# First layer's opening reordered with filler matmuls, threshold layer on whole score tiles

## The chip, the cores and the metric

One Trainium2 chip, eight cores. Every core runs the same program on its own batch element (1024 nodes, 64 features); nothing passes between cores. The time is the device time of the slowest core in microseconds (us), as the median of several runs. Engines of a core: PE (TensorE, matmul; PEld is its weight load), DVE (VectorE), ACT (ScalarE), POOL (GpSimd), SP (only issues DMAs here). Each engine works through its own instruction queue in order and waits on semaphores.

## What is computed

Four graph layers over one 1024 x 1024 adjacency, each followed by a residual add and a layernorm. The change touches two of them:

```python
# first layer (hypergraph): H is 1024 x 64 (nodes x edges)
h = x @ W
alpha = softmax(where(H.T > 0, leaky_relu(h @ a_node), -1e9))        # edges x nodes
agg = alpha @ h                                                       # edges x features
beta = sigmoid((h @ a_gn)[None, :] + (agg @ a_ge)[:, None])           # edges x nodes
all_he = elu(beta * h + (1 - beta) * agg)                             # edges x nodes x features
industry = (adj / rowsum(adj)) @ (x @ W_ind)
coefs1 = softmax(where(H > 0, tanh(elu(agg) @ fcW + fcb) @ av, -1e9)) # nodes x edges
g = einsum(coefs1, all_he)                                            # nodes x features
x = layernorm(x + gated mix of industry and g)
# threshold layer
e = leaky_relu(s1[:, None] + s2[None, :], 0.2)                        # 1024 x 1024
x = layernorm(x + elu(softmax(where(adj > 0.5, e, -9e15)) @ x))
```

## The kernel before

Tiles hold 128 partitions; 1024 nodes are eight tiles (NT) or two halves of 512 columns (HALVES). The program runs `first_layer`, `heads` and `output_layer` (the second graph layer), `threshold`, `causal`, one after the other; a stage begins when the one before has finished on all engines. The order of the work on each engine is written out by hand: one function per engine and stage, with semaphores between them.

**The opening of `first_layer`** (up to L662) prepares what the pair loop needs. SP loads `first`, `x`, `HT`, `H`, `xT`, `attention` in this order (L213 to L218). POOL waits for `H` and then issues eight loads of `adjT` and eight of `adj` (L257 to L261). PE computes the node scores, turns them (L335), and takes `rows_of` (h and v = x W_ind, by rows, in `g_ps`, L286) and `hidden_of` (hT, h by columns, in two halves, L291) from `xT`. DVE forms the masked edge logits, ACT their exponential `alphaT`. PE then multiplies `alphaT` with the rows (`agg`, L353). DVE divides by the sum (L632, L634), PE turns the result (`aggT`, L360) and computes a_ge on it (L366); ACT takes the tanh that gives beta (L517), and DVE splits beta into a high and a low part (`beta_lo`, L658). A second branch goes from `aggT` through elu (L640 to L645), fcW (L370), tanh and av (L373) to `coef_rows` (L660). On DVE, between the scores and the division, stand the split of v into high and low parts (L620, L622), the row sums of x and the centring of x (L623, L625), and three small copies of `av` (L628, L630).

**The pair loop** handles the 64 edges as 32 pairs s. PE spreads beta over the features (`spread`, L316) into one of two banks `beta_ps`; DVE makes y(s) from it (L668); ACT takes relu and exp (L527, L531); POOL adds the two (L269, all pairs but the last); PE spreads the coefficients; DVE multiplies (L703, four pairs behind); PE adds the product into `g_ps` by transposing matmuls (`turn`, L322, eleven pairs behind). On the way POOL normalises `coef_rows` (L264), PE transposes them (L392), and the spread of the coefficients starts once their low part is made (L683). `degrees` (L296) are 16 matmuls of a column of ones with `adjT`, eight for each half of the nodes; they stand in PE's queue behind the spreads of pairs 2 (s = 1), 3 (s = 2) and 4 (s = 3). ACT copies the degree row (L540), PE turns it (L400), DVE takes reciprocals (L686, L688), and `sums` (L301) multiply v with `adjT`.

**`keep_busy`** (L76) issues matmuls of ones with ones whose result nobody reads; eight of them run early in this stage (L331).

**`threshold`** works in 16 units u: half u // 8 of the columns of tile u % 8. `scores_of(u)` puts 128 x 512 scores in one of three banks (four transposes and one mask matmul, L1364, L1366), ACT takes leaky relu (`uplift`, L1407), POOL (even u) or DVE (odd u) adds the negated row maximum (L1328), ACT takes exp (L1433), PE multiplies with the values (L1389, two passes). The first eight units are scored ahead of the loop, the others inside it, one behind each product. DVE computes the maxima (L1453) in between. The end is done by halves c: PE turns the result (L1400); DVE divides (`divide`, L1469 to L1473); ACT takes exp while DVE adds max(o, 0) to x (L1479); DVE adds min(exp, 1) (L1483); then the layernorm steps of half 0 and half 1 alternate with `divide` and `finish` in DVE's queue (L1507 to L1516).

Of the kernel before, what the change touches and what calls it, by code (L numbers as in the profile page):

```python
# [136 lines left out]
def first_layer(nc, k, a):  # L137

    with ExitStack() as ctx:
# [44 lines left out]
        gT_ps, ug_ps = beta_ps[0][0:F, :], beta_ps[1]  # L184
        share_ps, d_ps, squares_ps = coef_ps[:, 0:NT], coef_ps[:, 512:512 + NT], coef_ps
# [26 lines left out]
        def _(sp):  # L212
            sp.dma_start(weights[:, :], a["first"]).then_inc(S["first_in"], 16)  # L213
            sp.dma_start(k.x[:, :, :], a["x"].rearrange("p (t c) -> p t c", c=F)).then_inc(S["x_in"], 16)
            sp.dma_start(raw_ht, a["HT"]).then_inc(S["ht_in"], 16)
            sp.dma_start(raw_h[:, :, :], a["H"].rearrange("p (t e) -> p t e", e=EDGES)).then_inc(S["h_in"], 16)
            sp.dma_start(xT, a["xT"]).then_inc(S["xT_in"], 16)
# [24 lines left out]
        def _(pool):  # L242
# [23 lines left out]
            for s in by_pool:  # L266
# [6 lines left out]
                if s == 10:  # L273
                    pool.wait_ge(S["kept_done"], 1)
                    pool.tensor_tensor(rest[:, :], coef[:, :].bitcast(F32), kept[:, :], ALU.subtract).then_inc(S["rest_done"], 1)
            pool.wait_ge(S["share_done"], 1)
# [6 lines left out]
        def _(pe):  # L283
# [55 lines left out]

            pe.wait_ge(S["xT_in"], 16)  # L340
# [6 lines left out]
            hidden_of(1)  # L347
# [6 lines left out]
            last.then_inc(S["agg_f"], 1)  # L354
            pe.wait_ge(S["gn_done"], 1)
# [8 lines left out]

            pe.wait_ge(S["aggT_sb"], 1)
            pe.matmul(small_ps[:, 136:137], aggT[0:F, :, :].rearrange("p a c -> p (a c)"), a_ge, start=True, stop=True).then_inc(S["q_f"], 1)  # L366
            pe.wait_ge(S["attention_in"], 16)
            pe.wait_ge(S["q_done"], 1)
            pe.wait_ge(S["he_done"], 1)
            pe.matmul(small_ps[:, 320:320 + EDGES], fcW[0:64, :], he[:, :], start=True, stop=True).then_inc(S["u_f"], 1)  # L370
            pe.wait_ge(S["tu_done"], 1)
# [5 lines left out]
            pe.wait_ge(S["beta_lo"], 2)  # L377
            spread(beta_ps[0], 0, beta, S["beta_f"])
            pe.wait_ge(S["lg_done"], 1)
            for s in range(PAIRS + 5):  # L380
# [3 lines left out]
                if s == 1:  # L384
                    pe.wait_ge(S["ones_set"], 2)
                    pe.wait_ge(S["adjT_in"], 16 * NT)
                    degrees(0, range(NT))
                if s == 2:
                    pe.wait_ge(S["coef_done"], 1)
                    pe.wait_ge(S["th_done"], 2)  # L390
                    for t in range(NT):
                        last = pe.transpose(coef_ps[0:EDGES, tile(t)], coef_rows[:, t, :], k.ident[:, :])  # L392
                    last.then_inc(S["coefT_f"], 1)
                    degrees(1, range(4))
                if s == 3:
                    degrees(1, range(4, NT)).then_inc(S["deg_f"], 1)
# [93 lines left out]
        def _(act):  # L490
# [16 lines left out]
            for n, ch in enumerate(HALVES):  # L507
                act.wait_ge(S["hT_f"], n + 1)
                act.activation(hT[:, ch], hT_ps[:, ch], ACT.Copy).then_inc(S["hT_sb"], 1)
            act.wait_ge(S["low_done"], 1)  # L510
# [62 lines left out]
        def _(dve):  # L573
# [9 lines left out]
            for half, p in enumerate((slice(0, 64), slice(64, 128))):  # L583
# [35 lines left out]
            dve.wait_ge(S["rows_sb"], 3)  # L619
            dve.tensor_copy(v_hl[:, :, 0, :], rows_ps[:, :, 1, :]).then_inc(S["v_hi"], 1)  # L620
            dve.wait_ge(S["v_hi"], 1)
            dve.tensor_tensor(v_hl[:, :, 1, :], rows_ps[:, :, 1, :], v_hl[:, :, 0, :].bitcast(F32), ALU.subtract).then_inc(S["v_lo"], 1)  # L622
            dve.reduce_sum(total_x[:, :], k.x[:, :, :], axis=AX_X).then_inc(S["summed"], 1)  # L623
            dve.wait_ge(S["summed"], 1)
            dve.scalar_tensor_tensor(out=k.x[:, :, :], in0=total_x[:, :].unsqueeze(2).broadcast_to([128, NT, F]), scalar=-1.0 / F,  # L625
                                     in1=k.x[:, :, :], op0=ALU.mult, op1=ALU.add).then_inc(S["centred"], 1)
            dve.wait_ge(S["attention_in"], 16)
            dve.tensor_copy(av_b[:, :], av.broadcast_to([128, 128])).then_inc(S["av_wide"], 1)  # L628
            for n, half in enumerate((0.5, -0.5)):
                dve.tensor_scalar(half_av[:, n:n + 1], av, half, None, ALU.mult).then_inc(S["av_wide"], 1)  # L630
# [4 lines left out]
                              rden[:, 0:1], None, ALU.mult).then_inc(S["agg_done"], 1)  # L635
            dve.wait_ge(S["aggT_f"], 1)
# [3 lines left out]
            dve.tensor_scalar(low[:, :], aggT[0:F, 0, :], 0.0, None, ALU.min).then_inc(S["low_done"], 1)  # L640
            dve.wait_ge(S["elow_done"], 1)
# [3 lines left out]
            dve.tensor_scalar(he[:, :], low[:, :], -1.0, None, ALU.add).then_inc(S["he_done"], 1)  # L645

# [79 lines left out]
            centred(total_ind, ind_rows[:, :, :], ind_rows[:, :, :], 2)  # L726
            centred(total_g, g_rows, g_part, 3)
# [556 lines left out]
def threshold(nc, k):  # L1284
# [7 lines left out]
    with ExitStack() as ctx:  # L1292
# [14 lines left out]
        elow, joined = (sb(n, [128, 2, 4, F]) for n in ("elow", "joined"))  # L1307
        s1_ps, s2_ps, less_ps, sums = pb("s1_ps", [128, N]), pb("s2_ps", [128, N]), pb("less_ps", [128, N]), pb("sums", [128, N])
        O_ps, sums_ps = sums[0:F + 1, :], s2_ps[:, 896:896 + F + 1]
        z_ps = (s1_ps[:, HALVES[0]], s1_ps[:, HALVES[1]], sums[:, HALVES[1]])  # L1310
        F_ps = [s2_ps[:, 512 * c:512 * c + 4 * (F + 1)].rearrange("p (q f) -> p q f", q=4) for c in range(2)]
        (ones_set, copied, folded, ident_set, s2_product, s2_done, s1_product, s1_done, s2_f, z_f, maxed, z_done, top_done, less_done, less_f,
         less_wide, up_done, t_pool, t_vector, e_done, av_done, lone_done, sums_f, means_done, att_done, f_turned, f_done,
         r_done, o_done, elow_done, join_done, x_done) = (sem(n) for n in (
            "ones_set", "copied", "folded", "ident_set", "s2_product", "s2_done", "s1_product", "s1_done", "s2_f", "z_f", "maxed", "z_done", "top_done",
            "less_done", "less_f", "less_wide", "up_done", "t_pool", "t_vector", "e_done", "av_done", "lone_done",
            "sums_f", "means_done", "att_done", "f_turned", "f_done", "r_done", "o_done", "elow_done", "join_done", "x_done"))
# [3 lines left out]
        by_vector = [u for u in range(UNITS) if u % 2 == 1]  # L1321
        by_pool = [u for u in range(UNITS) if u not in by_vector]

        def add_up(engine, u):
            j, half = u % NT, HALVES[u // NT]
            engine.wait_ge(up_done, u + 1)
# [23 lines left out]
        def _(pe):  # L1350
# [8 lines left out]
            def scores_of(u):  # L1359

                wait(pe, up_done, u - 2)
# [423 lines left out]
```

## Time and profile before

| | us |
|---|---|
| median of 3 runs (slowest core) | 471.86 (471.12 to 472.55) |
| the profiled execution | 471.23 |
| span of its slowest core (6) | 469.5 |
| spans of all cores | 462.3 to 469.5 |

On the slowest core PE is busy 413.4 us (88%), DVE 365.0 (78%), ACT 326.7 (70%), POOL 209.4 (45%). These are averages over five stages with different limits. The first layer takes about 134 us, the second graph layer 257, the threshold layer 42, the last layer 36. "Granted clock" is the share of full speed (2.4 GHz) at which TensorE ran; it has two levels, 1.00 and 0.50.

### The profile page before, as it was taken

To read this page: it belongs to the slowest core of one execution; us is meant where nothing else is said; L and a number is where in the kernel's file an instruction comes from. 1 tells how busy PE (TensorE), PEld (TensorE's weight loads), DVE (VectorE), ACT (ScalarE), POOL (GpSimd) and SP (SyncE) were. 2 spreads that over 40 slices of the span, in tenths; PEclk is the share of its full clock that TensorE was granted. 3 is DMA by queue.
4 is the path that set the end of the run, shared out by engine and by line. 5 is a ranking of instruction groups with operands and counts; after the bars stand their busy time and mean duration, and the time that the engine had idled before them with its cause. 6 is when DMAs were issued, how large, how long until landed. Compare 5 with 4: busy or idle time off the path is not lost. (4 is left out here: it accounts for less than half of the span.)

```text
span 469.5 us, 6424 instructions; the slowest of 8 cores (462.3 to 469.5 us)
## 1 busy us (share of the span) xinstructions
PE 413.4 (88%) x2214; PEld 318.8 (68%) x2216; DVE 365.0 (78%) x587; ACT 326.7 (70%) x514; POOL 209.4 (45%) x176
## 2 busy tenths in 40 slices
PE   6677899989989999999999999999999876794993
PEld 5435667767866787878787878878756665542772
DVE  6766978999758989999898989899756877826312
ACT  4477898999547888788787878788846841782321
POOL 4558889997016044434444434444407004442001
PEclk9767999999969999999999999999999995997898
DMA  5996200000000110110110011011000000000001
GB/s 102 286 195 132 59 2 0 1 0 1 2 0 0 24 23 24 23 24 23 24 23 10 14 25 22 24 23 25 1 1 1 1 0 2 0 1 1 0 0 24
DMA packets 13955, 13.43 MB, mean 29 GB/s; under 512 B 8482, under 2 KB 9698, under 8 KB 13922
## 3 DMA queue, kind: packets, MB, share of 16 engines
q1 hardware_dynamic: 11618, 6.72, 7.0%
q0 software_dynamic: 2304, 6.29, 5.9%
q8 instruction: 18, 0.29, 0.3%
q14 instruction: 15, 0.12, 0.1%
HBM read 14.82 MB, written 0.29 MB: 32 GB/s over the span
## 5 line engine op out<-in xcount | busy, mean ns | idle before, releaser
L1075 DVE TENSOR_TENSOR heads_PTl<-heads_T_ps,heads_PTh 128x512 fp32r<-128x512 f32 x128 | 83.8, 688 | 10.1 <-ACT heads_PTh L970 10.1
L1070 DVE CUSTOM_DVE_ANT_0 heads_neg<-layer_S_ps,program_mask 128x1024 f32<-128x1024 f32 x64 | 77.8, 1220 | 10.0 <-PE layer_S_ps L872 9.3
L970 ACT ACTIVATE heads_PTh<-heads_T_ps 128x512 fp32r<-128x512 f32 x128 | 69.2, 590 | 22.1 <-PE heads_T_ps L884 21.9
L979 ACT ACTIVATE heads_P<-heads_neg,heads_nmax 128x1024 f32<-128x1024 f32 x64 | 74.1, 1157 | 12.8 <-DVE heads_nmax L1070 10.4
L269 POOL TENSOR_TENSOR first_y<-first_y,first_e 128x1024 f32<-128x1024 f32 x31 | 73.6, 2397 | 6.4 <-ACT first_e L531 5.9
L872 PE MATMUL layer_S_ps<-heads_x_cols,heads_y_st 128*128 128x512 f32 x256 | 70.7, 399 | 3.3 <-DVE heads_y_st L1033 2.6
L884 PE MATMUL heads_T_ps<-program_ident,heads_P 128*128 128x128 f32 x512 | 68.4, 274 | 2.0 <-DVE heads_PTl L1075 1.9
L884 PEld LDWEIGHTS heads_T_ps<-program_ident,heads_P 128*128 128x128 f32 x512 | 59.4, 140 | 12.9 <-DVE heads_PTl L1075 4.9
L872 PEld LDWEIGHTS layer_S_ps<-heads_x_cols,heads_y_st 128*128 128x128 f32 x256 | 47.1, 188 | 18.5 <-DVE heads_y_st L1033 5.6
L895 PE MATMUL heads_O_ps<-heads_PTh,heads_x_rows 128*128 128x512 f32 x128 | 56.6, 442 | 0.0
L895 PE MATMUL heads_O_ps<-heads_PTl,heads_x_rows 128*128 128x512 f32 x128 | 50.6, 395 | 0.0
L668 DVE SCALAR_TENSOR_TENSOR first_y<-first_hT,first_agg,first_beta_ps 128x1024 f32<-128x1024 f32 x32 | 40.9, 1277 | 10.2 <-PE first_beta_ps L316 7.1
L527 ACT ACTIVATE first_y<-first_y,first_agg 128x1024 f32<-128x1024 f32 x32 | 36.8, 1150 | 12.4 <-DVE first_y L668 11.6
L1016 POOL TENSOR_TENSOR heads_att_sum<-heads_att,heads_att_below 64x512 f32<-64x512 f32 x14 | 18.0, 1283 | 45.2 <-issue 19.3
L1023 POOL CAST heads_cat_hi<-heads_cat 128x512 fp32r<-128x512 f32 x14 | 8.6, 613 | 64.7 <-ACT heads_cat L994 64.7
L703 DVE TENSOR_TENSOR first_y<-first_y,first_coef_ps 128x1024 f32<-128x1024 f32 x28 | 34.0, 1214 | 1.7 <-PE first_coef_ps L316 1.7
L531 ACT ACTIVATE first_e<-first_y 128x1024 f32<-128x1024 f32 x32 | 34.0, 1062 | 1.0
L322 PE MATMUL first_g_ps<-program_ident,first_y 128*128 128x128 f32 x256 | 32.1, 273 | 0.0
L322 PEld LDWEIGHTS first_g_ps<-program_ident,first_y 128*128 128x128 f32 x256 | 29.4, 141 | 3.5 <-ACT first_ti L551 0.4
L316 PE MATMUL first_coef_ps<-first_coef,first_sel 128*128 128x512 f32 x56 | 20.7, 451 | 7.8 <-DVE first_y L703 5.9
L895 PEld LDWEIGHTS heads_O_ps<-heads_PTh,heads_x_rows 128*128 128x128 f32 x128 | 24.3, 189 | 3.7 <-DVE heads_PTl L1075 0.5
L895 PEld LDWEIGHTS heads_O_ps<-heads_PTl,heads_x_rows 128*128 128x128 f32 x128 | 24.3, 190 | 3.1 <-issue 0.2
(382 smaller groups left out, 779.2 us busy)
## 6 DMA issues: line engine op xcount, KB each, us to landing
program_adjT<-in_adjT_dram POOLq DMA_DIRECT2D x8, 512.0 KB, 10.1
heads_rB<-row_dram SPq DMA_DIRECT2D x14, 256.0 KB, 3.9
program_mask<-in_adj_dram POOLq DMA_DIRECT2D x8, 256.0 KB, 19.7
program_wT<-in_WhT_dram SPq DMA_DIRECT2D x2, 256.0 KB
program_w_twice<-in_L_gnn_Wh_dram SPq DMA_DIRECT2D x2, 256.0 KB
program_x<-in_x_dram SPq DMA_DIRECT2D x1, 256.0 KB, 3.8
first_y<-in_HT_dram SPq DMA_DIRECT2D x1, 256.0 KB, 5.9
first_raw_h<-in_H_dram SPq DMA_DIRECT2D x1, 256.0 KB, 6.2
```

Of the source, the lines that this page charges most:

```text
L269: pool.tensor_tensor(ys, ys, e[s % 4][:, :], ALU.add).then_inc(S["t_pool"], 1)
L322: last = pe.matmul(g_ps[:, tile(t)], y[j % RING][:, tile(t)], k.ident[:, :], is_transpose=True, start=(j == 0 and t == 4 * n), stop=(j == ...
L527: act.activation(ys, ys, ACT.Relu, bias=agg[:, 1, s:s + 1], scale=-1.0).then_inc(S["w_done"], 1)
L531: act.activation(es, ys, ACT.Exp, scale=-1.0).then_inc(S["e_done"], 1)
L668: dve.scalar_tensor_tensor(out=y[s % RING][:, :], in0=hT[:, :], scalar=agg[:, 0, s:s + 1], in1=beta_ps[s % 2][:, :], op0=ALU.subtract, op1 ...
L872: last = pe.matmul(S_ps[r % 2][:, ch], y_st[u % 2][:, tile(i)], x_cols[:, part, ch], start=(part == 0), stop=(part == 1))
L884: last = pe.transpose(t_bank(t_item(c, j))[:, tile(q)], P[c % 2][:, q, tile(j)], k.ident[:, :])
L895: last = pe.matmul(O_ps[:, :], x_rows[:, j, :, :].rearrange("p a c -> p (a c)"), part[v % 4][:, :], start=(j == 0 and part is PTh), stop=( ...
L970: act.activation(PTh[n % 4][:, :], t_bank(t_item(n // 8, n % 8))[:, :], ACT.Copy).then_inc(pt_hi, 1)
L979: act.activation(P[c % 2][:, i % 4, :], neg[i % 2][:, :], ACT.Exp, bias=nmax[:, i % 2, :], scale=-1.0, accum_out=den[c % 2][:, i % 4:i % 4 ...
L1070: dve.tensor_tensor_reduce(neg[i % 2][:, :], S_ps[r % 2][:, :], k.mask[:, i, :], -1.0, 3.0e38, ALU.add, ALU.min, nmax[:, i % 2, :]).then_i ...
L1075: dve.tensor_tensor(PTl[n % 4][:, :], t_bank(t_item(n // 8, n % 8))[:, :], PTh[n % 4][:, :].bitcast(F32), ALU.subtract).then_inc(pt_lo, 1)
```

## The change

In the opening of `first_layer`: `xT` is loaded ahead of `H`; the second half of hT is computed behind `agg` in PE's queue; ACT makes the high part of v (between its two copies of hT), DVE the low part later (between two steps of elu); DVE only sums x, and POOL subtracts the mean after the pair loop; the copies of `av` go behind the division. Thirteen filler matmuls into unused columns (`spare`) stand ahead of five waits of PE: 3 ahead of `xT`, 1, 2 and 3 ahead of the small products, 4 ahead of the first spread, which is now issued by halves. The degrees move one to two pairs later, and to behind the transposes of `coef_rows`.

In `threshold`: scores and leaky relu go by whole tiles of 1024 columns in two buffers, all eight tiles ahead of the loop of products (with the spread of the first maxima behind the sixth). POOL adds ten units instead of eight (0 to 4, then the even ones), DVE six. elu is max(o, 0) + exp(min(o, 0)) - 1, where min is a DVE step of its own ahead of the exp.

```diff
@@ first_layer, SP
             sp.dma_start(raw_ht, a["HT"]).then_inc(S["ht_in"], 16)
+            sp.dma_start(xT, a["xT"]).then_inc(S["xT_in"], 16)
             sp.dma_start(raw_h[:, :, :], ...
-            sp.dma_start(xT, a["xT"]).then_inc(S["xT_in"], 16)
@@ POOL, behind the pair loop
+            pool.wait_ge(S["summed"], 2)
+            pool.tensor_tensor(k.x[:, :, :], k.x[:, :, :], total_x[:, :].unsqueeze(2).broadcast_to([128, NT, F]),
+                               ALU.subtract).then_inc(S["centred"], 1)
             pool.wait_ge(S["share_done"], 1)
@@ PE
+            keep_busy(pe, spare, ones, 3)
             pe.wait_ge(S["xT_in"], 16)
             rows_of(range(4))
...
             hidden_of(0)
-            hidden_of(1)
...
             last.then_inc(S["agg_f"], 1)
+            hidden_of(1)
             pe.wait_ge(S["gn_done"], 1)
...
+            keep_busy(pe, spare, ones, 1)
             pe.wait_ge(S["aggT_sb"], 1)
...
             pe.wait_ge(S["attention_in"], 16)
+            keep_busy(pe, spare, ones, 2)
             pe.wait_ge(S["q_done"], 1)
...
+            keep_busy(pe, spare, ones, 3)
             pe.wait_ge(S["tu_done"], 1)
...
-            pe.wait_ge(S["beta_lo"], 2)
-            spread(beta_ps[0], 0, beta, S["beta_f"])
+            keep_busy(pe, spare, ones, 4)
+            for n, ch in enumerate(HALVES):
+                pe.wait_ge(S["beta_lo"], n + 1)
+                last = pe.matmul(beta_ps[0][:, ch], ...)
             for s in range(PAIRS + 5):
...
-                if s == 1:
-                    pe.wait_ge(S["ones_set"], 2)
-                    pe.wait_ge(S["adjT_in"], 16 * NT)
-                    degrees(0, range(NT))
                 if s == 2:
...
                     last.then_inc(S["coefT_f"], 1)
-                    degrees(1, range(4))
+                    pe.wait_ge(S["ones_set"], 2)
+                    pe.wait_ge(S["v_lo"], 1)
+                    pe.wait_ge(S["adjT_in"], 16 * NT)
+                    degrees(0, range(5))
                 if s == 3:
-                    degrees(1, range(4, NT)).then_inc(S["deg_f"], 1)
+                    degrees(0, range(5, NT))
+                    degrees(1, range(3))
+                if s == 4:
+                    degrees(1, range(3, NT)).then_inc(S["deg_f"], 1)
@@ ACT, behind the first half of hT
+                if n == 0:
+                    act.activation(v_hl[:, :, 0, :], rows_ps[:, :, 1, :], ACT.Copy).then_inc(S["v_hi"], 1)
@@ DVE: removed between the scores and the division: v high, v low, x centred, copies of av
@@ DVE: added behind the division: copies of av; behind "low": v low; behind "he": total_x / F
@@ threshold
-        by_vector = [u for u in range(UNITS) if u % 2 == 1]
+        by_vector = [u for u in range(UNITS) if u >= 4 and u % 2 == 1]
-            engine.wait_ge(up_done, u + 1)
+            engine.wait_ge(up_done, j + 1)
-            for u in range(NT):
-                scores_of(u)
+            for j in range(6):
+                scores_of(j)
             spread(0)
-            scores_of(NT)
+            for j in range(6, NT):
+                scores_of(j)
+            pe.wait_ge(up_done, NT)
...
-                if u < NT - 1:
-                    scores_of(NT + 1 + u)
@@ ACT
+                act.activation(up[:, j, :], z_ps[j % 2][:, :], ACT.Prelu, bias=s2[:, j:j + 1], alpha=SLOPE)
@@ DVE, divide(c) and finish(c)
+                dve.tensor_scalar(low[:, c, :, :], o[c][:, :, 0:F], 0.0, None, ALU.min).then_inc(low_done, 1)
...
+                dve.wait_ge(elow_done, c + 1)
+                dve.scalar_tensor_tensor(out=joined, in0=o, scalar=0.0, in1=elow, op0=ALU.max, op1=ALU.add)
+                dve.scalar_tensor_tensor(out=norm.x[c], in0=joined, scalar=-1.0, in1=norm.x[c], op0=ALU.add, op1=ALU.add)
```

## Rows read from the trace of the kernel before

**Rows 1.** Span and mean granted TensorE clock, core 4.
```profile
core 4: 462.3 us, clock 0.959
```
**Rows 2.** Timeline of POOL, core 6 (start us, us, engine line op out<-in xcount [idle before]).
```profile
28.45 1.04 POOL L264 TENSOR_TENSOR first_coef_rows<-first_coef_rows,first_rweight 128x512 f32<-128x512 f32 x1 [10.63 <-DVE first_rweight L680]
...
47.77 2.43 POOL L269 TENSOR_TENSOR first_y<-first_y,first_e 128x1024 f32<-128x1024 f32 x1
...
82.72 31.31 POOL L269 TENSOR_TENSOR first_y<-first_y,first_e 128x1024 f32<-128x1024 f32 x13 [0.44 <-ACT first_e L531]
119.86 1.05 POOL L277 TENSOR_TENSOR first_straight<-first_rows,first_share 128x512 f32<-128x512 f32 x1 [5.84 <-DVE first_share L707]
```
**Rows 3.** Timeline of POOL, core 4.
```profile
28.25 1.05 POOL L264 TENSOR_TENSOR first_coef_rows<-first_coef_rows,first_rweight 128x512 f32<-128x512 f32 x1 [11.60 <-DVE first_rweight L680]
...
45.75 9.41 POOL L269 TENSOR_TENSOR first_y<-first_y,first_e 128x1024 f32<-128x1024 f32 x4
...
77.83 31.30 POOL L269 TENSOR_TENSOR first_y<-first_y,first_e 128x1024 f32<-128x1024 f32 x13 [0.44 <-ACT first_e L531]
```
**Rows 4.** Timeline of the opening, core 6, all engines.
```profile
9.03 4.56 POOL L259 DMA_DIRECT2D program_adjT<-in_adjT_dram  x8 [6.27 <-DMA first_raw_h<-in_H_dram]
...
10.12 1.16 PE L286 MATMUL first_g_ps<-first_weights,first_y 64*128 64x128 f32 x8 [0.69 <-DMA first_y<-in_xT_dram]
...
12.12 1.88 PE L291 MATMUL first_beta_ps<-first_y,first_weights 64*128 64x512 f32 x4
...
12.81 0.37 ACT L503 ACTIVATE first_rows<-first_g_ps 128x256 f32<-128x256 f32 x1
...
13.93 1.15 PE L353 MATMUL first_beta_ps<-first_rows,first_alphaT 128*64 128x65 f32 x16
...
16.37 0.15 DVE L632 RECIPROCAL first_rden<-first_beta_ps 64x1 f32<-64x1 f32 x1
...
20.58 1.29 DVE L658 TENSOR_TENSOR first_beta<-first_beta_whole,first_beta 64x512 fp32r<-64x512 f32 x2 [0.29 <-ACT first_beta L522]
...
21.90 0.69 DVE L660 TENSOR_TENSOR first_coef_rows<-first_beta_ps,first_mask_ne 128x512 f32<-128x512 f32 x1
...
23.34 1.28 DVE L668 SCALAR_TENSOR_TENSOR first_y<-first_hT,first_agg,first_beta_ps 128x1024 f32<-128x1024 f32 x1 [0.75 <-PE first_beta_ps L316]
```
**Rows 5.** Timeline of the loop's start, core 6 (each engine's own answer).
```profile
28.43 3.57 PE L296 MATMUL first_g_ps<-program_adjT,program_ones 128*1 128x512 f32 x8 [2.53 <-DMA program_adjT<-in_adjT_dram]
...
33.26 1.18 PE L296 MATMUL first_g_ps<-program_adjT,program_ones 128*1 128x512 f32 x4
...
32.67 1.28 DVE L668 SCALAR_TENSOR_TENSOR first_y<-first_hT,first_agg,first_beta_ps 128x1024 f32<-128x1024 f32 x1 [3.15 <-PE first_beta_ps L316]
34.94 1.28 DVE L668 SCALAR_TENSOR_TENSOR first_y<-first_hT,first_agg,first_beta_ps 128x1024 f32<-128x1024 f32 x1 [0.99 <-PE first_beta_ps L316]
...
38.29 1.22 DVE L703 TENSOR_TENSOR first_y<-first_y,first_coef_ps 128x1024 f32<-128x1024 f32 x1 [0.82 <-PE first_coef_ps L316]
...
33.54 1.02 ACT L537 ACTIVATE first_coef<-first_coef_ps 64x1024 fp32r<-64x1024 f32 x1 [1.75 <-PE first_coef_ps L392]
```
**Rows 6.** Stretches of core 6 (first) and core 3: length, busy by engine, PEclk.
```profile
40.00:42.00 2.00, 2.00 (x8) 1.16 (x8) 0.70 (x1) 1.23 (x2) 1.48 (x1) 0.50 0.69 167
...
14.00:16.00 2.00, 2.00 (x3) 0.79 (x3) 1.81 (x4) 0.65 (x2) 2.00 (x5) 0.50 0.96 279
```
**Rows 7.** Timeline of the threshold layer, core 6 (POOL's row from its own answer).
```profile
399.19 1.34 ACT L1407 ACTIVATE threshold_up<-threshold_s_ps,threshold_s 128x512 f32<-128x512 f32 x2
...
403.12 4.96 POOL L1328 TENSOR_TENSOR threshold_P<-threshold_up,threshold_less 128x512 f32<-128x512 f32 x4 [8.28 <-ACT threshold_less L1411]
...
405.20 1.04 PE L1389 MATMUL threshold_sums<-threshold_P,threshold_values 128*65 128x512 f32 x2 [2.34 <-ACT threshold_P L1433]
...
422.82 2.74 PE L1389 MATMUL threshold_sums<-threshold_P,threshold_values 128*65 128x512 f32 x6
...
428.88 0.42 DVE L1483 SCALAR_TENSOR_TENSOR program_x<-threshold_elow,threshold_joined 128x256 f32<-128x256 f32 x1
```

## Prediction before the run

> **What bounds the kernel now.** I read first the spans of the cores. The time is that of the slowest, core 6 with 469.5 us, yet core 4 runs the same program in 462.3 [rows 1]; the reader should see that something differs by core, and that a gain on core 6 counts only as far as the other slow cores share it. Then POOL's timeline in the first layer. On core 6 POOL starts the pair loop's work at 28.45 and ends it at 82.72 + 31.31 = 114.03, 85.6 us later [rows 2]; on core 4 it goes from 28.25 to 109.13, 80.9 us [rows 3]. In the later part POOL runs without gaps, 31.31 / 13 = 2.41 us a pair [rows 2]: POOL sets the pace there, and the 4.7 us between the cores are gaps before that. What follows POOL's last pair is the same work on every core, so the first layer gets shorter by what POOL starts earlier and by what it idles less.
>
> The timeline of the loop's start shows where gaps come from. On core 6 the first eight degree matmuls wait 2.53 us for adjT and run from 28.43 to 32.0; the spread of y(3) stands behind them in PE's queue, and DVE idles 3.15 us [rows 5]. Those eight take 0.45 us each, four later ones 0.3 [rows 5]: TensorE is at half clock first, then at full; the stretch at 40 to 42 shows it at 0.50 again, with PE busy throughout [rows 6]. The opening's timeline shows a serial chain: agg 13.93, reciprocal 16.37, last beta_lo 21.87, y(0) 23.34 [rows 4]. In the threshold layer PE waits 2.34 us ahead of the first product and then hardly at all [rows 7]: PE sets the pace.
>
> **The opening.** Counted on core 6. The first hT half takes half of 1.88 us and ends at 13.06; the last rows copy ends at 13.18 [rows 4], so agg can start near 13.35 instead of 13.93: -0.6. The DVE steps between (split of v, centring, copies) no longer stand ahead of the reciprocal, which follows agg directly at 14.55 instead of 16.37. But PE now has the second hT half (0.94) and four transposes (about 0.5) ahead of the aggT product, which starts near 15.75 instead of 16.95: -1.2. A filler costs at most 0.3 at full clock (1.18 / 4, a matmul of the same width [rows 5]), about 0.24 within a run of them; the single one lies under DVE's copy of aggT. The low part of v (512 columns on DVE, 0.69 as coef_rows [rows 4]) now stands between two steps of elu and costs that branch 0.3; the scaling of total_x costs 0.1. The tanh chain keeps about -0.9. The high part of v costs nothing on ACT, which waits there; if that cover went, it would be 0.6. Two and three fillers stand ahead of the small products: at full clock 0.5 and 0.7 us, inside waits of PE of 0.5 to 0.8. The last beta_lo then ends near 21.05 instead of 21.87. The four fillers (1.0) end before it, and because the first half of the spread has gone ahead, only one matmul follows; y(0) starts behind coef_rows at 21.7 instead of 23.34, where it waited 0.75 us for the spread at half clock [rows 4]. Sum: -1.65. Bounds: 0 (the fillers at half clock, 0.45 each, so that the spread ends near 23) and -2.1 (elu not delayed). I take -1.65, as PE has little idle left there.
>
> The swap on SP: xT lands where H did, 9.03, and H where xT did, 10.12 [rows 4]. DVE needs H only behind the maximum, about 10.4: nothing. xT comes 1.1 earlier, but the three fillers hold PE until about 10.1: nothing gained. POOL waits for H, so its sixteen load issues move by 1.1 us, and adjT, which let the degrees start at 28.43 [rows 5], lands near 29.5. `adj` follows it; the 23 loads that SP holds back for `adj` are needed 70 us later, so they cost nothing.
>
> **The loop's start.** POOL's first step moves from 28.45 to about 26.75, its coefficients are done at 27.8, their transposes by PE at 28.9. Then adjT at 29.5, five degrees at half clock (2.2), the two matmuls of spread 4 (0.9), so y(4) starts near 32.6 instead of 34.94 [rows 5]; y(3) is no longer held up. The low part of the coefficients, the first coefficient spread and the remaining degrees follow; the first product moves from 38.29 [rows 5] to about 35.6, -2.7. What is late next is the degree row: DVE's reciprocals stand ahead of the second product, ACT's copy ahead of relu(5), so e(5) comes at 40.5 to 41.3, while POOL has finished pair 4 at 39.7: a gap of 0.8 to 1.6. Pair 6 on POOL (47.77 before [rows 2]) moves to 45.0 to 46.1; I take 45.9. From there core 6 needed 114.03 - 47.77 = 66.3 and core 4 109.13 - 45.75 = 63.4 [rows 2, 3]. With degrees and coefficient spreads now dense up to 39, the second fall of the clock should mostly not come; I take 64.3, the end at 110.2, -3.8. Other cores start up to 0.6 later, so for the slowest I count -3.5. Bounds: -1.7 (only the earlier start, 85.6 kept) and -6.4 (26.75 + 80.9 = 107.65). POOL's new subtraction has the shape of L277, 1.05 us, and falls into the 5.84 us in which POOL waits there [rows 2]: nothing; without that wait, 1.05.
>
> **The threshold layer.** PE does the same scores, products and spreads as before, in another order. Leaky relu of 1024 columns is not in the trace: below, 1.02 for a 1024-column copy out of PSUM [rows 5]; above, two halves, 1.34 [rows 7]. I take 1.12, nearer to the single instruction. Scores of a tile take PE 1.31 (two units of 0.655, the pace of the leaky relus too), so with two buffers PE need not wait: 1.12 plus two releases of about 0.05 is under 1.31. At 1.34 it is over, and each of six tiles costs up to 0.15 plus a weight load: +1.2. All scores end near 407.4; last leaky relu and first exp put the first product at 409.4, a gap of 2.0 where there were 2.34 and two of 0.3. After that sixteen products run at PE's pace, 2.74 / 3 = 0.9 each; POOL's ten adds (1.24 each, 4.96 / 4 [rows 7], from about 406.2) end at 418.6, where PE needs the last of them at 423. PE ends near 424.6 instead of 425.56 [rows 7]: -0.95. The end gets longer: half 0 has min ahead of exp and the join behind it, +0.85, and its layernorm sum holds `divide(1)` in DVE's queue by 0.45; half 1 adds min, and its join stands behind exp (steps of 256 columns, 0.42 each [rows 7]). The last step of x, 428.88 [rows 7], comes 1.25 later relative to the last product. Net +0.3, between -0.3 and +1.5.
>
> **Sum.** -3.5 + 0.3 = -3.2. Against the profiled execution, 471.23 with a span of 469.5 and 1.7 around it, that is 468.0. The median of the runs lies 0.6 above the profiled one, so I predict 468.6.
>
> **Rivals.** *The wait only moves* (adjT): the loads start 1.1 later on all cores; if contention makes adjT come at 31 or later on the slowest core, y(4) starts past 34, POOL waits 2.5 us for e(5), and only some 0.9 us of the opening's 1.65 remains, +0.3 in the threshold layer: 471.2. For it: core 6 waits 2.53 us there already; against: POOL has 1.5 us in hand at pair 4.
>
> *All cores go core 4's way*: start at 26.75, 80.9 us, the end at 107.65, -6.4 + 0.3: 465.7. For it: filled waits and no second clock drop; against: five cores of eight showed that drop.
>
> *The fillers run at half clock* (slower): on core 3 PE was busy 2.00 of 2.00 us at 14 to 16 at 0.50 [rows 6]. At half clock the rows, both hT halves and agg (1.16 + 1.88 + 1.15 [rows 4]) take 4.2 more, and some 2.5 us of the thirteen fillers of 0.45 fall outside waits: y(0) at 28.4, POOL's start at 33.5, its end between 114.4 and 119.1 by the two loops of [rows 2, 3]. Near the lower end, at 115.4, that is +1.4 against 114.03, with +0.3: 473.6. It decides where one core falls to half clock ahead of its agg. Against: core 3 fell after an idle of PE ahead of xT, and that is where the first three fillers stand. The Trainium skill, "TensorE: Matmul & The Clock Gate", Part 1, says that "the default state is throttled, and activity releases the throttle"; by that rule the fillers would hold full clock, and the sum stays 468.6, while core 3's row, busy and still at half, leaves room for 473.6.
>
> That the change does not do what it says I see no room for: all moved steps are separate instructions.
>
> **How the numbers follow.** About 0.3%, 1.4 us, is what a measurement of this kernel can tell from no change: faster is under 470.4, slower over 473.3. Forecast 0.58, all cores like core 4 0.14, the wait only moves 0.20, fillers at half clock 0.08. The forecast's own bounds (first layer -1.7 to -6.4, threshold -0.3 to +1.5) reach from 465 to 472; nearly all of it is faster. Faster 0.72, same 0.20, slower 0.08. The range from 465.5 to 471.7 takes in the faster case and most of the moved wait, and leaves out the fillers' case and half of the edges.
>
> **What would show it.** Right: y(0) near 21.7; no idle of 3 us ahead of y(3); PEclk 1.00 from 9 to 22; POOL's L264 near 26.8 and its loop ending under 111 on the slowest core; PE's last threshold product about 1 us earlier within the layer, the layer's end about 0.3 later. Wrong: degrees waiting for adjT past 30.5, half clock in the opening, PE waiting on leaky relu between score tiles, or POOL gaps at pairs 4 to 8 as large as before.

## The result and the profile after

The change took 5 us off: 466.57 us (466.37 to 466.79) against 471.49 (470.96 to 472.55) in the same comparison, a ratio of 0.9893 with a 95% interval of 0.9873 to 0.9913. The prediction was 468.6, within 465.5 to 471.7. The profiled execution took 466.42 us.

| us | before | after |
|---|---|---|
| span, slowest core | 469.5 (core 6) | 464.7 (core 1) |
| span, fastest core | 462.3 (core 4) | 462.4 (core 4) |
| end of the first layer, over the cores | 128.8 to 134.6 | 129.9 to 130.8 |
| length of the threshold layer, over the cores | 40.7 to 42.1 | 39.4 to 41.0 |

Spans and mean granted clock after (core 4 answers to [rows 1]):

```profile
core 1: 464.7 us, clock 0.956
...
core 4: 462.4 us, clock 0.958
```

The fastest core is no faster than it was. The change made the eight cores alike, and the time is that of the slowest.

POOL in the first layer on core 6, which answers to [rows 2] (start, us, engine, line, operation, tiles, count, idle before):

```profile
27.65 1.04 POOL L265 TENSOR_TENSOR first_coef_rows<-first_coef_rows,first_rweight 128x512 f32<-128x512 f32 x1 [10.46 <-DVE first_rweight L692]
...
41.89 2.41 POOL L270 TENSOR_TENSOR first_y<-first_y,first_e 128x1024 f32<-128x1024 f32 x1 [1.48 <-ACT first_e L546]
...
46.63 9.40 POOL L270 TENSOR_TENSOR first_y<-first_y,first_e 128x1024 f32<-128x1024 f32 x4
57.37 2.39 POOL L270 TENSOR_TENSOR first_y<-first_y,first_e 128x1024 f32<-128x1024 f32 x1 [1.34 <-ACT first_e L546]
...
79.81 31.30 POOL L270 TENSOR_TENSOR first_y<-first_y,first_e 128x1024 f32<-128x1024 f32 x13 [0.45 <-ACT first_e L546]
111.05 2.05 POOL L278 TENSOR_TENSOR program_x<-program_x,first_total_x 128x512 f32<-128x512 f32 x1
116.95 1.04 POOL L281 TENSOR_TENSOR first_straight<-first_rows,first_share 128x512 f32<-128x512 f32 x1 [3.85 <-DVE first_share L719]
```

POOL starts 0.8 earlier and ends 2.9 earlier; the gap at pair 5 is 1.48, that at pair 10 (at 57.37) 1.34. All eight cores now have the second gap, at 1.32 to 1.36; before it was 1.9 on five cores, 0.7 on one and 0.2 on two. That is why core 4 is no faster: its POOL starts 1.7 earlier (26.51 instead of 28.25) and ends 0.3 later (109.46 instead of 109.13), with gaps of 0.95 and 1.33 at these pairs where it had none and 0.23. The centring of x takes 2.05 us and still leaves 3.85 idle behind it.

The loop's start on core 6 (DVE's answer, then PE's), which answers to [rows 4, 5]:

```profile
22.53 1.28 DVE L680 SCALAR_TENSOR_TENSOR first_y<-first_hT,first_agg,first_beta_ps 128x1024 f32<-128x1024 f32 x1
...
33.69 1.28 DVE L680 SCALAR_TENSOR_TENSOR first_y<-first_hT,first_agg,first_beta_ps 128x1024 f32<-128x1024 f32 x1 [3.79 <-PE first_beta_ps L320]
...
37.05 1.22 DVE L715 TENSOR_TENSOR first_y<-first_y,first_coef_ps 128x1024 f32<-128x1024 f32 x1 [0.83 <-PE first_coef_ps L320]
...
28.75 1.92 PE L399 MATMUL first_coef_ps<-program_ident,first_coef_rows 128*64 128x128 f32 x8 [1.63 <-POOL first_coef_rows L265]
30.32 2.48 PE L300 MATMUL first_g_ps<-program_adjT,program_ones 128*1 128x512 f32 x5
32.60 1.05 PE L320 MATMUL first_beta_ps<-first_beta,first_sel 128*128 128x512 f32 x2
```

No idle stands ahead of y(3) any more, and none of the degrees waits for adjT, but DVE now waits 3.79 us for the spread of y(4), which stands behind the transposes of the coefficient rows and five degrees. Both run at half clock; the five degrees take 0.50 each, where the later ones of [rows 5] took 0.3. Stretches of core 3 (length, busy by engine, granted clock third from last, then DMA), against [rows 6]:

```profile
14.00:16.00 2.00, 2.00 (x18) 1.23 (x18) 1.54 (x7) 1.01 (x2) 2.00 (x5) 1.00 1.14 301
...
28.00:30.00 2.00, 1.33 (x7) 1.12 (x8) 1.83 (x2) 1.96 (x3) 2.00 (x2) 0.50 1.02 165
...
40.00:42.00 2.00, 2.00 (x12) 1.37 (x11) 1.62 (x4) 1.70 (x2) 0.52 (x2) 1.00 0.89 183
```

Full clock in the opening, half from about 27 to 34, and no second fall around 40.

The threshold layer on core 6 (ACT, POOL, PE and DVE, each its own answer), which answers to [rows 7]:

```profile
392.84 1.11 ACT L1419 ACTIVATE threshold_up<-threshold_s_ps,threshold_s 128x1024 f32<-128x1024 f32 x1 [8.83 <-PE threshold_s_ps L1378]
...
401.33 12.34 POOL L1340 TENSOR_TENSOR threshold_P<-threshold_up,threshold_less 128x512 f32<-128x512 f32 x10 [11.41 <-ACT threshold_less L1423]
...
404.41 1.04 PE L1406 MATMUL threshold_sums<-threshold_P,threshold_values 128*65 128x512 f32 x2 [1.81 <-ACT threshold_P L1447]
...
416.45 2.74 PE L1406 MATMUL threshold_sums<-threshold_P,threshold_values 128*65 128x512 f32 x6
...
423.55 0.42 DVE L1496 SCALAR_TENSOR_TENSOR program_x<-threshold_joined,program_x 128x256 f32<-128x256 f32 x1
```

Worked out from such rows, the layer's parts over the eight cores:

| us | before | after |
|---|---|---|
| first score to first product | 9.1 to 9.9 | 13.1 to 14.2 |
| first product to the end of the last | 20.35 on five cores, 22.05 on three (0, 1, 5) | 14.8 |
| from there to the layer's end | 7.1 | 8.1 |

The 22.05 is seen in two stretches and two products of core 1 of the kernel before, which the prediction did not read (stretches first, then PE's timeline):

```profile
400.00:404.00 4.00, 2.08 (x6) 1.14 (x7) 4.00 (x7) 1.73 (x3) 4.00 (x4) 0.81 0.00 0
404.00:408.00 4.00, 4.00 (x16) 1.96 (x14) 3.44 (x10) 2.35 (x4) 0.80 (x1) 0.77 0.00 0
...
401.92 1.43 PE L1389 MATMUL threshold_sums<-threshold_P,threshold_values 128*65 128x512 f32 x2 [2.20 <-ACT threshold_P L1433]
404.43 1.74 PE L1389 MATMUL threshold_sums<-threshold_P,threshold_values 128*65 128x512 f32 x2
406.65 1.02 PE L1389 MATMUL threshold_sums<-threshold_P,threshold_values 128*65 128x512 f32 x2
```

TensorE waited 2.2 us for the first exponential, its clock fell, and the first two products took 1.43 and 1.74 us instead of 1.02, with the scores between them slower as well. The other five cores waited as long (2.25 to 2.34 us) and kept full clock.

The new layer's length still differs by 1.6 us between the cores, and goes with the granted clock at its start. The shortest (39.4) is on core 4, the longest (41.0) on core 1, the slowest core of all; from 390 to 392, core 1 first:

```profile
390.00:392.00 2.00, 2.00 (x10) 1.74 (x10) 1.01 (x1) 0.00 (x0) 0.14 (x1) 0.50 0.00 0
...
390.00:392.00 2.00, 1.95 (x17) 1.81 (x17) 1.53 (x3) 0.34 (x1) 0.22 (x1) 1.00 0.02 4
```

### The profile page after: what moved, and what is told of

Same layout as the page of the kernel before. It is cut to its first block and busy times, and to the rows that moved or that the text cites. A ratio compares the mean times of both kernels' runs of the same rounds, so it can differ in the third digit from the quotient of the medians.

```text
span 464.7 us, 6457 instructions; the slowest of 8 cores (462.4 to 464.7 us)
## 1 busy us (share of the span) xinstructions
PE 413.2 (89%) x2229; PEld 317.6 (68%) x2229; DVE 362.9 (78%) x586; ACT 325.8 (70%) x507; POOL 213.6 (46%) x179
## 5 line engine op out<-in xcount | busy, mean ns | idle before, releaser
L680 DVE SCALAR_TENSOR_TENSOR first_y<-first_hT,first_agg,first_beta_ps 128x1024 f32<-128x1024 f32 x32 | 40.7, 1276 | 8.4 <-PE first_beta_ps L320 5.3
```

What stands on the lines that cost most here:

```text
L680: dve.scalar_tensor_tensor(out=y[s % RING][:, :], in0=hT[:, :], scalar=agg[:, 0, s:s + 1], in1=beta_ps[s % 2][:, :], op0=ALU.subtract, op1 ...
```

## The experiments

Each kernel was timed against the kernel before on the same chip. A ratio's interval is some 0.2% to either side, so differences under 1 us between two experiments are not settled by the times alone; there the traces are named. The first layer in the traces, each as the range over the eight cores:

| us | first y | idle ahead of y(3) | idle ahead of y(4) | end of POOL's loop | end of the layer |
|---|---|---|---|---|---|
| before | 22.9 to 26.9 | 0 to 3.2 | 1.0 to 1.3 | 109.1 to 114.0 | 128.8 to 134.6 |
| after | 21.4 to 22.5 | 0 | 3.1 to 3.8 | 109.4 to 111.1 | 129.9 to 130.8 |
| no fillers | 21.3 to 22.5 | 0 | 3.4 to 3.8 | 109.5 to 110.9 | 129.7 to 130.8 |
| degrees in old places | 21.4 to 22.4 | 1.3 to 4.6 | 1.0 to 1.8 | 108.2 to 114.1 | 127.5 to 134.0 |
| degrees alone moved | 23.0 to 27.0 | 0 | 2.9 to 3.8 | 111.0 to 115.5 | 131.8 to 135.4 |
| fillers in the loop | 21.4 to 22.4 | 0 | 1.6 | 107.8 to 108.8 | 126.9 to 129.5 |
| spread of y(4) ahead | 21.5 to 22.6 | 0 | 0.1 | 108.3 to 109.9 | 127.3 to 130.9 |
| elu, fillers and spread | 21.4 to 22.4 | 0 | 0 | 107.3 to 108.4 | 128.3 to 128.8 |

**The two layers apart.** The kernel before with the new first layer, and with the new threshold layer:

> Before, with the first layer's part of the change alone. The prediction's sum: -3.5 us against before, 0.3 better than the whole change would be. Rival, read from the trace of after (slowest core of either profile): first layer -4.1, and the threshold layer still as before, with three of eight cores at half clock for some us inside it (products 22.05 us instead of 20.35): -3.5 to -4.3, so 0.3 to 1.1 worse than the whole change. First layer's end on the slowest core: 130.4 to 131.

> Before, with the threshold layer's part alone. The prediction's sum: +0.3 us, between -0.3 and +1.5. Rival from the trace of after: the layer gets shorter by 0.4 on a core that kept its clock and by 1.7 more on one that lost it between the scores and the products, so -0.4 to -1.1 on the slowest core; from the first product to the last 14.8 us on every core, tail 8.1 instead of 7.1.

First layer alone: 468.18 us, ratio 0.9933 (0.9916 to 0.9950), -3.2 us. Threshold layer alone: 470.09, ratio 0.9977 (0.9965 to 0.9988), -1.1. Both differences are the ratio's, times 471.49; by the bare medians of that comparison (470.97 before) they are -2.8 and -0.9. Together -4.3, at the edge of the interval of the whole. The first layer's term of -3.5 holds; the threshold layer's +0.3 does not. In the first kernel products take 22.05 on four cores, in the second 14.8 on all.

**No fillers.**

```diff
-            keep_busy(pe, spare, ones, 3)
             pe.wait_ge(S["xT_in"], 16)
...
-            keep_busy(pe, spare, ones, 4)
             for n, ch in enumerate(HALVES):
```

> After, without the thirteen filler matmuls ahead of five waits; the order of everything else is kept. Theory that the fillers hold the clock: half clock again from about 18 to 19 us (on single cores from 13 on), first y at 22.5 to 23.5 instead of 21.5 to 22.5, POOL's first step 0.7 to 1.5 later, on a core that falls early up to 4 later; slowest core +1 to +3 us against after. Rival (the order alone is the gain, the fillers are idle work): within 0.3 us of after, first y within 0.2 of after.

466.61 us, ratio 0.9903 (0.9885 to 0.9921): as after. Stretches of core 3, and its first y (DVE's answer):

```profile
18.00:20.00 2.00, 0.84 (x4) 0.59 (x4) 1.67 (x10) 1.98 (x5) 0.21 (x1) 1.00 1.11 301
20.00:22.00 2.00, 1.10 (x2) 0.58 (x2) 1.90 (x3) 0.56 (x2) 0.00 (x0) 0.52 1.02 340
...
22.33 1.28 DVE L675 SCALAR_TENSOR_TENSOR first_y<-first_hT,first_agg,first_beta_ps 128x1024 f32<-128x1024 f32 x1 [0.25 <-PE first_beta_ps L383]
```

Half of each theory holds. The fillers do hold the clock (without them it is 0.50 from between 18 and 22 on, with them from between 24 and 28), but the stretch between is paced by ACT and DVE: the first y waits 0.25 for a spread at half clock, and that is all. The fillers also cost about as much. On core 6 of after, the single filler (L79) still runs when DVE has copied aggT (17.22 + 0.29), and the a_ge product (L372) starts 0.42 behind the copy; without fillers (last two rows) it starts 0.19 behind it. The other cores show the same.

```profile
17.22 0.29 DVE L645 COPY first_aggT<-first_beta_ps 128x128 f32<-128x128 f32 x1 [1.26 <-PE first_beta_ps L365]
17.52 0.48 PE L79 MATMUL first_beta_ps<-program_ones 128*128 128x512 f32 x1
17.93 0.38 PE L372 MATMUL first_beta_ps<-first_weights,first_aggT 64*128 64x1 f32 x2
...
16.67 0.29 DVE L640 COPY first_aggT<-first_beta_ps 128x128 f32<-128x128 f32 x1 [1.26 <-PE first_beta_ps L364]
17.15 0.38 PE L370 MATMUL first_beta_ps<-first_weights,first_aggT 64*128 64x1 f32 x2
```

At the degrees, where PE is on the path, the clock is at half either way. The rival's result stands.

**The degrees: old places, and alone.** After, with them behind the spreads of pairs 2, 3 and 4 again; and before, with nothing but their move.

```diff
+                if s == 1:
+                    pe.wait_ge(S["adjT_in"], 16 * NT)
+                    degrees(0, range(NT))
                 if s == 2:
...
-                    degrees(0, range(5))
+                    degrees(1, range(4))
```

> After, with the degree matmuls back in their old places (behind the spreads of pairs 2, 3 and 4). Theory of the prediction (in the old places they wait for adjT and hold up the spread of y(3), on some cores more than on others): DVE idle ahead of y(3) of 1 to 3 us on several cores, POOL gaps at pairs 5 and 7 again, its loop ending 1 to 3 later on the slowest core; +1 to +2.5 us against after. Rival (the new place only moves the wait: the trace of after shows 3.0 to 3.8 us of DVE idle ahead of y(4) on every core): within 0.5 us of after, or faster on the cores where adjT has landed by 26.

470.48 us, ratio 0.9985 (0.9970 to 0.9999): 3.9 slower than after, more than expected. PE on core 4 and core 1, DVE on core 4:

```profile
28.20 3.46 PE L300 MATMUL first_g_ps<-program_adjT,program_ones 128*1 128x512 f32 x8 [4.71 <-DMA program_adjT<-in_adjT_dram]
...
25.18 3.32 PE L300 MATMUL first_g_ps<-program_adjT,program_ones 128*1 128x512 f32 x8 [1.72 <-DMA program_adjT<-in_adjT_dram]
...
32.16 1.28 DVE L679 SCALAR_TENSOR_TENSOR first_y<-first_hT,first_agg,first_beta_ps 128x1024 f32<-128x1024 f32 x1 [4.57 <-PE first_beta_ps L320]
```

adjT lands between 25.0 and 28.2, by core. The opening reaches the degrees earlier than before, and so waits longer for it: what the opening gained goes into this wait on the late cores, while the early ones end the layer at 127.5, sooner than in after.

> Before, with the degree matmuls alone moved one to two pairs later. Theory that their move is nearly all of the first layer's gain (undoing it alone cost 3.9 us): POOL starts as before at 28 to 29 us, no gap at pair 7, all cores' loops end within 2 us of each other at 111 to 113, -1.5 to -3 us against before. Rival (opening and move only count together, as the opening's gain of 1.5 us is lost in the old wait): 0 to -1.

471.27 us, ratio 1.0001 (0.9979 to 1.0023): no gain, which is nearer to the rival. The trace tells why only in part. Seven cores have spans of 466.6 to 468.8, and end POOL's loop at 111.0 to 111.7, as the theory said. Core 1 (PE's answer, its stretch, its first y) lies at half clock from about 11 to 21, as core 3 did before [rows 6]:

```profile
10.35 2.00 PE L286 MATMUL first_g_ps<-first_weights,first_y 64*128 64x128 f32 x8 [0.52 <-DMA first_y<-in_xT_dram]
...
12.00:14.00 2.00, 2.00 (x11) 2.00 (x11) 1.40 (x3) 1.02 (x2) 2.00 (x4) 0.50 1.03 270
...
27.01 1.28 DVE L670 SCALAR_TENSOR_TENSOR first_y<-first_hT,first_agg,first_beta_ps 128x1024 f32<-128x1024 f32 x1 [0.74 <-PE first_beta_ps L316]
```

Its span is 471.4. Six of the twelve executions of this kernel have a core of 470.0 or more; the other six took 469.5 to 470.8, against 469.8 to 471.8 for the thirteen of seventeen of the kernel before that have no such core: a small part of the expected gain is there. So a later degree takes the adjT wait out of the path, and the early xT takes out a wait of PE behind which single cores fell to half clock: with the old opening two cores of 24 profiled did, with the new one none of 88. That wait was up to 1.31 us before (core 3); in the run without fillers PE goes on to the rows without any on all eight cores, so it is not the fillers that take it out. Neither part alone gains more than 0.7 us (the new opening with the degrees in their old places). That the order of the two loads does it was not tried by itself, and whether the late cores without a profile had fallen too is not known.

**The wait that moved.** After, with thirteen more fillers ahead of the spreads of y(2) and y(3) and of the transposes; and after, with the spread of y(4) ahead of the transposes.

```diff
+                    if s in (1, 2):
+                        keep_busy(pe, coef_ps[:, 0:512], ones, 4 * s - 2)
                     wait(pe, S["y_done"], s)
...
                 if s == 2:
+                    keep_busy(pe, coef_ps[:, 0:512], ones, 5)
                     pe.wait_ge(S["coef_done"], 1)
```

> After, with thirteen more filler matmuls (2 ahead of the spread of y(2), 6 ahead of that of y(3), 5 ahead of the transposes of the coefficient rows), in waits of PE of 0.5, 1.8 and 1.6 us. Theory that the half clock from 25 to 34 us costs time: full clock through the loop's start, transposes 1.0 instead of 1.9, five degrees 1.4 instead of 2.5, DVE idle ahead of y(4) 1.3 to 1.8 instead of 3.0 to 3.8, POOL's gap at pair 5 gone; -1.0 to -1.5 us against after. Rival (that stretch is paced by POOL and ACT, and PE's clock matters there as little as in the opening): within 0.3 us.

> After, with the spread of y(4) put ahead of the transposes of the coefficient rows and of the first degrees in PE's queue. Theory that those two in front of the spread make the 3.0 to 3.8 us of DVE idle and, through it, POOL's gap at pair 5: idle ahead of y(4) under 0.5, low part of the coefficients 1 to 2 us earlier, gap at pair 5 under 0.3; -1.0 to -1.5 us against after. Rival (the gap at pair 5 comes from the degree row, which ACT copies ahead of relu(5), and the degrees end as late as before): gap as before, within 0.3 us.

466.19 us, ratio 0.9887 (0.9866 to 0.9908), and 466.14, ratio 0.9888 (0.9867 to 0.9908). Both mechanisms are there: the gap at pair 5 is gone on all cores in the first and at most 0.24 in the second, the loop ends 2.3 and 1.2 earlier on the slowest core. The times gained 0.4, within the uncertainty. The fillers' gain is given back twice: from POOL's last pair to the layer's end after took 19.5 to 20.6 and now 19.1 to 21.0, and from there to the threshold layer 255.8 to 256.8 and now 255.9 to 257.9, longest on the cores that come earliest.

**The end of the threshold layer.** After with the old form of elu, and after with half 0 turned two products earlier.

> After, with the end of the threshold layer as before: max(o, 0) is added to x beside the exp, and min(exp, 1) comes last; whole score tiles kept. Theory that the new form of elu is all of the longer tail: tail from the last product to the layer's end 7.1 us instead of 8.14, the whole -1.0 against after. Rival (the tail is longer because the second half's division stands behind the first half's layernorm sum in DVE's queue, whatever the form): -0.3 to -0.4 only.

> After, with the first half of the threshold layer's result taken and turned two products earlier (behind the eleventh product instead of the thirteenth). Theory that the second half's division waits in DVE's queue behind the first half's layernorm sum: it starts right behind its transposes, tail from the last product to the layer's end 7.3 to 7.5 instead of 8.14; -0.6 to -0.8 us. Rival (PE and the second half's own steps set the tail): 8.1 as in after, within 0.2 us.

465.14 us, ratio 0.9872 (0.9851 to 0.9894), and 465.72, ratio 0.9881 (0.9858 to 0.9903). The tail is 7.1 on every core in the first, 7.46 in the second, where the theory said 7.1 and 7.3 to 7.5. PE's transposes of half 1 and DVE's division of it, in after and with the old form (core 6):

```profile
419.87 0.46 PE L1412 MATMUL threshold_s_ps<-program_ident,threshold_att 65*128 65x65 f32 x4 [0.68 <-ACT threshold_att L1427]
421.19 0.42 DVE L1481 TENSOR_TENSOR threshold_o<-threshold_s_ps,threshold_means 128x260 f32<-128x260 f32 x1
...
420.01 0.46 PE L1412 MATMUL threshold_s_ps<-program_ident,threshold_att 65*128 65x65 f32 x4 [0.68 <-ACT threshold_att L1427]
420.64 0.42 DVE L1481 TENSOR_TENSOR threshold_o<-threshold_s_ps,threshold_means 128x260 f32<-128x260 f32 x1
```

Both take away the same wait: in after, half 1's division stands behind half 0's layernorm sum and starts 0.86 behind its own transposes; in either run it starts 0.17 behind them. That is 0.7 of each gain; the old form takes a further 0.35 off, with one step less in half 1's own chain. So they should not add up; they were not tried together.

**The clock in the old threshold layer.** The new first layer, the old threshold layer and eight fillers:

```diff
             pe.wait_ge(copied, 1)
+            keep_busy(pe, less_ps[:, HALVES[1]], k.ones, 8)
             for u in range(UNITS):
```

> Before, with the first layer's part of the change, and with eight filler matmuls in the old threshold layer, in PE's wait of 2.3 us ahead of the first product. Theory that the threshold layer's gain is mostly the clock (three of eight cores fall to half in that wait, and their products take 22.05 us instead of 20.35): products 20.35 on every core, slowest core -0.8 to -1.7 against the first layer's part alone (ratio 0.9933), which gives most of what the whole change has over it. Rival (the gain comes from the order and the width of the scores, clock or not): products as before the fillers, no gain, or a loss up to 0.3 from the fillers themselves.

466.53 us, ratio 0.9906 (0.9892 to 0.9919): -1.3 against the first layer alone by the ratios, whose intervals just touch, and as good as the whole change within the uncertainty. The rows carry the reading: products take 20.4 on all eight cores, where the first layer alone had 22.05 on four. Core 1, PE and a stretch:

```profile
397.81 2.19 PE L79 MATMUL threshold_less_ps<-program_ones 128*128 128x512 f32 x8
400.31 1.07 PE L1402 MATMUL threshold_sums<-threshold_P,threshold_values 128*65 128x512 f32 x2 [0.30 <-ACT threshold_P L1446]
401.87 1.02 PE L1402 MATMUL threshold_sums<-threshold_P,threshold_values 128*65 128x512 f32 x2
...
400.00:404.00 4.00, 3.70 (x17) 1.92 (x17) 4.00 (x9) 2.98 (x6) 3.29 (x3) 1.00 0.00 0
```

**The best version.** Old elu with the loop's fillers, and both with the spread of y(4) ahead:

> After, with the old end of elu and the thirteen further fillers at the loop's start together. If the two add up: tail of the threshold layer 7.1, POOL's loop ending at 107.8 to 108.8, -1.3 to -1.8 us against after, a ratio of 0.985 to 0.9865. Rival (what the first layer gains in its loop is given back to the half clock in its tail and in the next layer's start): the old elu's -1.0 alone, 0.987.

> As the run with the old end of elu and the thirteen fillers, and the spread of y(4) goes ahead of the transposes of the coefficient rows too. Theory that POOL's remaining gap at pair 10 (0.6 us) still comes from late pairs at the start: gap under 0.3, a further -0.3. Rival (ACT's extra copies at pairs 6 to 10 set that gap): gap 0.5 to 0.6, no further gain.

465.14 us, ratio 0.9873 (0.9859 to 0.9888), no better than the old elu alone, so the rival, although the tail is 7.1 and POOL's loop ends at 107.7 to 108.9 as the theory said; and 464.27, ratio 0.9855 (0.9838 to 0.9871), 7 us under before and the lowest time of all, though the 0.9 to the old elu alone lies within the uncertainty. POOL on core 1 of the last, its gap at pair 10 at 0.20 where the fillers alone left 0.6:

```profile
28.35 14.20 POOL L270 TENSOR_TENSOR first_y<-first_y,first_e 128x1024 f32<-128x1024 f32 x6
...
54.46 2.39 POOL L270 TENSOR_TENSOR first_y<-first_y,first_e 128x1024 f32<-128x1024 f32 x1 [0.20 <-ACT first_e L551]
...
76.92 31.27 POOL L270 TENSOR_TENSOR first_y<-first_y,first_e 128x1024 f32<-128x1024 f32 x13 [0.45 <-ACT first_e L551]
```

## Why the prediction was right, and where it was not

*The first layer* (-3.5) measured -3.2. The reading that core 6's time lay in POOL's gaps, and that the slowest core counts, held; from pair 6 on POOL needed 64.5 us (111.11 - 46.63), where 64.3 was taken, and the second fall of the clock did not come. (The prediction counts that fall on five cores before; core 7 had it too, for half as long.) Part of the nearness is luck. POOL's loop ended 2.9 earlier on the slowest core, 0.6 short of the count, while the layer's end moved by 3.8, from 134.6 to 130.8: the work behind the loop, taken as the same on every core, took 20.5 on core 6 before and 19.9 on core 2, the last one after.

The slower rival (fillers at half clock) did not happen on any core. The rival in which all cores go core 4's way, 465.7, lies nearer to the time than the forecast, but not by its mechanism: the loop ended at up to 111.1, not 107.65, and the rest came from the threshold layer.

*The first y* came 0.8 earlier on core 6, not 1.65; over the cores it is 1.85 on average (23.85 to 22.00), and 1.5 without core 3, which was at half clock before. On core 6 agg started at 14.02, no earlier than before, because the rows started at 10.93 instead of 10.12. The reciprocal did move, to 15.17, but the aggT product only from 16.95 to 16.70, not to 15.75 (whose own terms, 14.5 + 0.94 + 0.5, add up to 15.94): agg was 0.7 later than counted, the second half of hT took 1.12 instead of 0.94, and the four transposes 0.65 instead of 0.5. The single filler, taken to lie under DVE's copy, outlasted it, and the last beta_lo ended at 21.85, as before. What core 6 gained is the 0.75 that y(0) had waited for its spread, which now goes by halves. Part of this term was put down to fillers at full clock. They ran at full clock, and were worth nothing in time. The sentence of the Trainium skill, "TensorE: Matmul & The Clock Gate", Part 1, that activity releases the throttle agrees with both traces (1.00 with the fillers, 0.50 without); the time does not hang on it here.

*adjT* was to land 1.1 later, at 29.5, from the swap on SP. It did not: by the DMA records it landed at 23.7 to 28.3 on the eight cores before and at 24.1 to 28.4 after, 0.5 later on average, and the degrees after start at 29.2 to 30.3 without a wait. The rival of the moved wait was right in that a wait moved, and wrong in its cause: y(4) came at 33.69, not at 32.6, since POOL's first step came 0.9 later than counted and the transposes took 1.92 at half clock, not 1.1. The gap at pair 5 has the predicted size (0.8 to 1.6; measured 0.79 to 1.48), but by luck, as both of its ends are late: on core 6 POOL was ready at 40.4, not 39.7, and e(5) came at 41.8, not by 41.3. The gap of 1.3 at pair 10 came on top, and the prediction does not name it. The run with the degrees alone moved has it on all cores too (1.32 to 1.35), with the degrees in the old places it is 1.1 to 1.95; that the later degrees make it is likely, and was not taken further.

*POOL's centring* is 2.05, not 1.05, and as hidden as it was said to be.

*The threshold layer* is the step that failed: +0.3, with -0.3 as its lower bound, measured -1.1. Two errors add up. On a core that kept its clock the term was 0.7 too high: first score to last product fell by 1.45 on core 6 (30.22 to 28.77), not 0.95, as sixteen products and what lies between took 14.8 instead of 15.2 and the wait ahead was 1.81; the tail grew by 1.04, not 1.25. And three cores of eight had lost 1.7 us to the clock in a wait that the prediction read on one core alone, on core 6, where nothing fell. Eight fillers in that wait bring the same gain, within the uncertainty, without the rest of the layer's change. The leaky relu of 1024 columns at 1.11 is the 1.12 that was taken.

## What to carry to other kernels

Where all cores must end, read each stage on all of them: a change that takes a clock fall or a late transfer out of the path shows only on the cores that had it, and two such parts may be worth nothing apart and much together. Before filling an idle TensorE, ask whether it is on the path right after: thirteen fillers in the opening bought nothing, and the one that outlasted its wait cost time; eight ahead of the first product bought 1.3 us. A gain at the start of a layer is worth only what is left of it at the end.

## What was not expected of the hardware

The clock can fall while the records show TensorE busy. In the tail of the first layer, with the loop's fillers, on core 0, PE works on matmuls of one column from 120.0 to 123.9 and then on products of 128 columns:

```profile
120.00:122.00 2.00, 1.96 (x17) 1.86 (x16) 1.41 (x3) 0.69 (x2) 0.00 (x0) 1.00 0.00 0
122.00:124.00 2.00, 1.69 (x9) 1.72 (x9) 0.85 (x2) 0.17 (x1) 0.00 (x0) 0.61 0.01 4
124.00:126.00 2.00, 2.00 (x11) 2.00 (x11) 1.53 (x4) 0.90 (x4) 0.42 (x1) 0.50 0.00 0
```

And POOL's subtraction of a broadcast from x took 2.02 to 2.08 us in every profile that has it, its multiplication with a broadcast of the same shape 1.04, while a subtraction and a multiplication of 1024 plain columns took 2.39 and 2.41. Why was not tried.
